# One block-attention stage: the output layer norm of an older batch moved to the end of VectorE's loop body

### Which function is being tuned?

```python
z = norm(x)                                   # taken by the kernel as z; x is the residual stream
q, k, v = z @ Wq + bq, z @ Wk + bk, z @ Wv + bv
attn = softmax(mask(q @ k.T * d ** -0.5)) @ v
x1 = layernorm(z + attn) * ln1_g + ln1_b      # the inner norm
f = relu(x1 @ ff1_w + ff1_b)
x = x + layernorm(x1 + f @ ff2_w + ff2_b) * ln2_g + ln2_b   # the outer norm
```

### What does the change do?

In trips 3 to 6, where a step `soon` still exists, VectorE ran the outer norm of step p - 3 (with the statistics of its result) between the attention mean of `last` and the addition of the value bias of `soon`. Now it runs it in these trips too where trips 7 to 9 already had it: behind the input norm of `later`, and ahead of the sum of `older` that ends the body. The instructions are the same; only their order on VectorE differs.

```diff
@@ -2136,8 +2136,6 @@
             own_k_vector(k, dve, s, soon, 3)
         if last:
             mean_vector(k, dve, s, last)
-        if soon and p >= 3:
-            outer_norm_vector(k, dve, s, s.steps[p - 3])
         if soon:
             own_v_vector(k, dve, s, soon, 3)
         if last:
@@ -2154,7 +2152,7 @@
             constants_vector(k, one)
             dve.wait_ge(*k.loaded["L1_xattn"])
             own_v_vector(k, dve, one, own, HI + 3)
-        if p >= 3 and not soon:
+        if p >= 3:
             outer_norm_vector(k, dve, s, s.steps[p - 3])
         if p == B - 1:
             norms_part_vector(k, dve, one.norms, 0)
```

### What does the profiler show before the change?

The page is one execution under the profiler, slowest core; times in us unless marked ns, Lnnn a source line. Parts: engine busy times, 40 slices in busy tenths (PEclk is TensorE's granted clock), DMA queues, the critical chain, the costliest instruction groups (busy, mean ns, idle before and its releaser), DMA issues.

```text
span 3269.5 us, 52265 instructions
## 1 busy us (share of the span) xinstructions
PE 2994.8 (92%) x20671; PEld 1988.3 (61%) x20671; DVE 1886.4 (58%) x6444; ACT 1235.8 (38%) x1935; POOL 454.0 (14%) x470
## 2 busy tenths in 40 slices
PE   7999999989898879888988899997999999998988
PEld 4666667865555546555655556565676667765653
DVE  5534343799998357765677867574234444334455
ACT  2222222336564523323333458653233333323443
POOL 0010001123442300000010346410000000000000
PEclk9999999989898999989999779998999999998999
DMA  3000000010000100000000011100000000000000
GB/s 125 1 1 1 1 1 1 1 51 2 1 1 1 33 32 1 1 5 1 1 1 1 22 31 26 48 2 27 1 1 1 1 1 1 1 1 2 8 1 26
DMA packets 22029, 37.76 MB, mean 12 GB/s; under 512 B 2132, under 2 KB 19733, under 8 KB 20760
## 3 DMA queue, kind: packets, MB, share of 16 engines
q1 hardware_dynamic: 20968, 34.02, 3.1%
q10 hardware_dynamic: 816, 0.39, 0.0%
HBM read 26.81 MB, written 2.10 MB: 9 GB/s over the span
## 4 chain that ended last, share of the span: by engine, by line
PE 75%; DVE 17%; ACT 5%; issue 2%; DMA 0%; SPq 0%; DVEq 0%; POOL 0%; ACTq 0%; POOLq 0%
PE ps L414 43%; DVE arena L567 4%; PE ps L613 3%; ACT arena L648 2%; PE ps L515 2%; PE ps L2998 2%; PE ps L2306 2%; PE ps L3017 2%; PE ps L2260 2%; PE ps L660 2%; PE ps L1534 2%; PE ps L701 2%; DVE arena L1872 1%; PE ps L2871 1%; PE ps L552 1%
## 5 line engine op out<-in xcount | busy, mean ns | idle before, releaser
L414 PE MATMUL ps<-weights,arena 128*128 128x256 f32 (+4 forms) x2480 | 705.4, 434 | 24.1 <-ACT arena L1681 5.6
L414 PEld LDWEIGHTS ps<-weights,arena 128*128 128x128 f32 (+1 forms) x2480 | 468.3, 199 | 193.7 <-issue 95.4
L414 PE MATMUL ps<-arena,weights 128*128 128x256 f32 (+4 forms) x1726 | 559.2, 472 | 14.5 <-DMA weights<-in_w_L_attn 5.8
L414 PEld LDWEIGHTS ps<-arena,weights 128*128 128x128 f32 (+1 forms) x1726 | 316.3, 191 | 217.9 <-issue 154.1
L414 PE MATMUL ps<-arena 128*128 128x256 f32 (+4 forms) x1618 | 426.6, 417 | 6.0 <-ACT arena L4533 1.5
L414 PEld LDWEIGHTS ps<-arena 128*128 128x128 f32 (+2 forms) x1618 | 298.1, 188 | 115.6 <-issue 75.1
L648 ACT ACTIVATE arena<-ps 77x2048 f32<-77x2048 f32 (+1 forms) x112 | 210.0, 1875 | 176.1 <-PE ps L613 160.8
L567 DVE TENSOR_REDUCE arena<-ps 128x16 f32<-128x1232 f32 (+2 forms) x96 | 179.1, 1865 | 151.0 <-PE ps L545 53.1
L829 POOL TENSOR_TENSOR x<-x,weights 128x512 f32<-128x512 f32 x32 | 43.8, 1370 | 1243.9 <-DVE arena L795 1196.3
L1872 DVE MATCH_REPLACE8 arena<-arena 128x77 f32<-128x77 f32 x1024 | 214.3, 223 | 0.0
L2273 ACT ACTIVATE arena<-ps 128x1536 f32<-128x1536 f32 x128 | 185.7, 1452 | 73.5 <-PE ps L2262 67.1
(11 more groups left out here) (410 smaller groups left out, 4518.5 us busy)
## 6 DMA issues: line engine op xcount, KB each, us to landing
arena<-arena SPq DMA_DIRECT2D x156, 32.0 KB
weights<-in_w_L_ffn SPq DMA_DIRECT2D x1, 3848.0 KB, 11.6
weights<-in_w_L_attn SPq DMA_DIRECT2D x1, 3840.0 KB, 14.8
weights<-in_w_L_xattn SPq DMA_DIRECT2D x3, 1024.0 KB, 6.3
weights<-in_w_L_ffn SPq DMA_DIRECT2D x1, 3072.0 KB, 10.4
x<-in_x SPq DMA_DIRECT2D x2, 1024.0 KB
weights<-in_w_L_xattn SPq DMA_DIRECT2D x1, 2048.0 KB, 7.3
out<-x SPq DMA_DIRECT2D x8, 256.0 KB, 2.2
```

The costliest lines, as they stand in the source:

```text
L414: ins = k.nc.tensor.matmul(out, lhsT, rhs, start=start and i == 0, stop=i == n - 1)
```

### What were the times without the change?

| what | value |
|---|---|
| time, median of 3 runs | 3271.24 us (3260.12 to 3272.0) |
| the profiled execution: time, span | 3271.24 us, 3269.5 us |
| TensorE (PE) busy | 2994.8 us, 92% of the span |
| VectorE (DVE) busy | 1886.4 us, 58% |
| ScalarE (ACT) busy | 1235.8 us, 38% |
| GpSimd (POOL) busy | 454.0 us, 14% |
| chain that ended last | PE 75%, DVE 17%, ACT 5%, issue 2% |
| mean granted TensorE clock | 0.95 |

### Faster or slower?

New time over old: 1.0073, so slower.

| | time, us | ratio to before |
|---|---|---|
| before | 3269.4, median of 4 runs (3260.12 to 3272.0) | |
| changed | 3288.16, median of 4 runs (3282.52 to 3294.82) | 1.0073, 95% interval 1.0057 to 1.0088 |

The change made the kernel slower by 0.73%. The ratio rests on all 23 runs of the changed kernel on record (3282.52 to 3298.95 us, median 3291.22); it makes the difference 0.0073 x 3269.4 = 23.9 us (18.6 to 28.8), where the two medians of the table differ by 18.8 us.

The account below looks back on a forecast made before the run. The prediction took a TensorE, VectorE and ScalarE loop through the row maxima as the bound. The late norm's 15.1 us gave 3286.3 us, and 1.7 us for the clock made 3288 us, range 3279 to 3297.

Parts of the forecast that it names:

- the norm at its old place is nearly free: VectorE before the value bias (L761): removing the 6.03 us norm leaves it idle until the same 1293.64; later norms start as before.
- the late norm costs 4.15 us in each of three trips and 2.6 us in the fourth, 15.1 us: Before the next trip's first row maximum: norm exceeds idle 0.52 and 1.28 us; trips 3-5 add 12.45 us, trip 6 2.6.
- the clock term: TensorE after its longer pause: granted clock may drop for a few microseconds now and then; 1.7 us in all, an allowance.
- The rival that the norm had held back the value bias and the inner norm: Without the norm there, both run earlier and x1 comes sooner, 0.41 us regained in four trips: about 3268 us; faster 0.03.
- A second rival: From the sum-ahead experiment, not the prediction: TensorE waits 2.86 us for the sum's bank; freeing it gives 3268 to 3275 us.

### Why was the prediction right on the pause and short on the clock?

**The change was forecast slower, by 16.8 us, and it was slower by 23.9 us (18.6 to 28.8).** That the median of 3288.16 us lies beside the 3288 forecast is in part luck: before, with a fourth run, had a median of 3269.4 us, below the 3271.24 that the forecast added to, and all 23 runs of the changed kernel have a median of 3291.22 us.

**The main cause** is that VectorE's outer norm, 6.03 us long, left a stretch in which VectorE had nothing else to do and went to one where VectorE's next results were awaited. At its old place it stood in front of a value bias that TensorE's product released anyway: with the norm gone VectorE waited 6.37 us there, for 0.41 before, and the bias started no sooner. At its new place there were 0.5 and 1.3 us of idle time, and the first row maximum of the next trip, for which TensorE's second scores wait, came 3.98 us late for each of trips 3, 4 and 5 and 3.52 us late for trip 6: 15.5 us. Moving the norm only one place, to just behind the value bias, gave the same 3.97 us in each of trips 3 to 5 (2.39 in trip 6) and 1.0065 of the time; so it isn't the place next to the row maximum that costs: a place right behind that wait costs the same.

**The step "the norm at its old place is nearly free"** held: the value bias started 7.06 us after the start of the attention mean's last instruction with and without the norm between them. The work was the same (VectorE busy 1884.9 us for 1886.4); only the waits moved.

**The step "the late norm costs 4.15 us in each of three trips and 2.6 us in the fourth, 15.1 us"** held in sum (15.5) and missed in the last trip. In trips 3 to 5 it measured 3.98: in the rows each instruction starts some 0.08 us before the end of the one ahead, which the forecast's sum left out but for once (the sum of step p - 2 ends at 1308.5 there and the maximum starts at 1308.45). In trip 6, without a clash with GpSimd, the norm would have added 2.39 us, as the kernel with the norm moved by one place showed; with it, 1.13 us more. In trips 3 to 5 an input norm stands between the inner norm and the outer one and runs beside the first of GpSimd's two additions, and the outer norm's small instruction that is held in trip 6 comes when both are over; in trip 6 there is no input norm, and this instruction took 1.19 us in place of 0.17.

**The step that failed is the size of the clock term.** The prediction allowed 1.7 us in all for a granted clock that might fall "now and then". It fell behind each of the four late norms of the changed kernel: after a pause of TensorE of 2.4 to 2.9 us the granted clock stood at 0.50, which is 1.2 in place of 2.4 GHz, the second scores' eight matmuls took 2.09 us for 1.14, and the stretch from the first row maximum to the third took 9.56 to 10.17 us for 8.19. That is 6.97 us. That it is the clock was shown by repeating 2.6 us of matmuls inside the pause: in three of the four places the clock then stayed at 1.00 and the stretch took 8.19 us again, and 5.66 us of the 22.4 went in the trace (the time of the whole kernel, 1.0067 of that before, is too noisy to show it). That the pause of 2.4 us or more is what lowers it holds for these three only: at the fourth place the clock fell although no pause was longer than 1.5 us, and it fell once so, too, in the kernel with the norm moved by one place. Why is open. The Trainium skill says of this in "TensorE: Matmul & The Clock Gate", section "What's actually happening", that throttling is the default state and activity releases it; the trace agrees, with a granted clock of 0.50 behind the pause of trip 5 and 1.00 some 7 us later.

The price stood in the trace before, at the first row maximum of the next stage, where TensorE paused 2.29 and 1.55 us around the same transpose:

```profile
1428.07 0.66 PE L701 MATMUL ps<-ident,arena 128*128 128x128 f32 x4 [2.29 <-DVE arena L795]
1430.27 1.04 PE L515 MATMUL ps<-masks,identb 128*128 128x256 bf16 x4 [1.55 <-DVE arena L567]
1431.24 2.09 PE L552 MATMUL ps<-arena 32*128 32x512 f32 x8
```

The eight matmuls of the second scores took 2.09 us, and the second maximum started 5.46 us behind the first (1433.39 and 1427.93), the same figures as behind the late norms; four times the 1.37 us over 4.09 would have made 5.5 us of the 6.97, in place of 1.7.

**The rival that the norm had held back the value bias and the inner norm** fell: from the mean to the value bias it was 7.06 us with and without the norm between them.

**A second rival, that the late sum holds TensorE's transpose and so the trip,** looked good in the waits of the changed kernel (2.4 to 2.9 us in each trip on the sum). With the sum put ahead of the norm the transpose waited no more, TensorE then waited 4.98 us for the row maximum, and the kernel took 1.0092 of the time before. The wait for the sum is where the loss was seen, and the norm behind the wait for the value product is what made it.

### What carries over to other kernels?

Work that nobody waits for soon belongs in front of an instruction that another engine releases late: there it cost nothing here, as it was no longer than that wait. Add up, from the new place on, the idle times up to the next instruction that another engine waits for; what didn't fit came through in full here, once per trip. When the sum shows a pause of TensorE of 2 us or more that was not there, take the price of the matmuls behind it from a place in the same trace where such a pause stood already: here the clock added 6.97 us to the 15.46 us of delay.

### What did the runs show of the hardware?

- The granted clock fell to 0.50 behind pauses of TensorE of 2.4 to 2.9 us, four times in four in the changed kernel, and cost 1.4 to 2.0 us each time. In the kernel with the pause filled, and in the one with the norm moved by one place, it fell once each without a pause above 1.5 us; why isn't known.
- A VectorE instruction of 0.17 us (two values per partition) took 1.19 us while GpSimd added two 128x512 tensors in on-chip memory, and ended within 0.02 us of the second addition. The input norm is slowed too: its two instructions took 1.69 us beside GpSimd's additions, and the same two took 0.73 us in trip 7 of the changed kernel, where GpSimd was idle.

```profile
1413.68 0.73 DVE L795 TENSOR_SCALAR arena<-x,norm,rstd 128x256 f32<-128x256 f32 x2 [0.15 <-DVE rstd L280]
```
